# A vision tower on one core: the order of the five engines in the image loop written anew, and the grey image made in place

## The chip, the core and the metric

The kernel runs on one core of one Trainium2 chip. Five engines work side by side there, each through its own list of instructions in the order in which the program wrote them: PE (TensorE, matmuls and transposes by matmul), DVE (VectorE), ACT (ScalarE), POOL (GpSimd) and SP (SyncE, which here does nothing but issue DMAs). They meet at semaphores only. The metric is the device time of one execution, in microseconds (us); lower is better.

## The reference

Eight images of 3 x 256 x 256 go through one edge filter and two transformer layers. After the filter an image is a matrix of 256 tokens (its rows) by 256 channels, float32 throughout:

```python
h = edges(x)                       # grey = 0.2989 R + 0.587 G + 0.114 B; two 3x3 Scharr filters; sum of |.| / 2
h = h + attention(layernorm(h))    # 16 heads of 16, softmax over 256 x 256 scores for each head
h = h + ternary_linear(layernorm(h))           # weight rounded to -1, 0, 1 times a scale
h = h + linear_attention(layernorm(h))         # 16 heads, 64 exp features for queries and keys
h = h + gated_feed_forward(layernorm(h))       # 8-bit fake quantisation; its scale is a maximum over ALL images
```

Because of that last maximum no image can enter the feed-forward before all eight are through the layers ahead of it.

## The kernel before

The program has two parts. `per_image_layers` takes the eight images through everything up to the layernorm ahead of the feed-forward; `gated_feed_forward` does the rest for all of them and isn't touched. An image is 128 partitions by two tiles of 256; every matrix of it lies in SBUF for good or for a pass of the loop.

The first part is a software pipeline written by hand. Each engine has a function `step(i)`, and inside it a fixed list of calls, each for image i plus or minus an offset: on PE, for instance, a step holds softmax attention of image i, the projection and the ternary layer of image i-1 and linear attention of image i-2. `present(i)` says which offsets are real images. `run_steps(engine, step, behind, ahead)` writes the first and last steps out with constants and puts the ones between in a hardware loop. Nothing plans the order: it is the order of the calls in `step`, on each engine apart, and the waits sit inside the called functions. One turn of this pipeline is called a pass below.

The names that matter, in the order in which an image meets them (L0 is softmax attention, L1 linear attention):

- **Grey image.** SP's `load_x` brings the three colour planes into `xin` (one buffer; it waits until the grey image before has been made). ACT's `gray_red` writes 0.2989 R into `gray_r`, which is another name for the tile `ao`; DVE's `gray` adds the other two colours and writes the padded image `gpad`. SP's `write_padded` sends it to DRAM, `read_columns` brings it back as shifted strips into `columns`, and PE's `conv` (L1044) makes the edges with the filter bands `wconv`. DVE's `make_bands` has built the bands from the taps once, at the start.
- **Tokens and QKV.** ACT's `edge_maps`, DVE's `tokens`, then a layernorm: `norm_stats` (DVE), `rstd_of` (POOL), `norm_apply` (DVE). PE turns the tokens (L1029) and multiplies by the weights: `queries_keys` (L1066) and `value_product` (L1074). ACT's `biased` adds the bias; that of the L0 keys has been scaled once by DVE's `scale_key_bias`, which waits for the whole of the first QKV load (`qkv_in[0]`: weights, key bias, value bias).
- **Splitting.** Scores are formed in bfloat16 from three parts of each float32 number. ACT's `high_parts` makes the first part, DVE's `split_high`, `split_middle` and `split_low` the others. SP's `stack_part` copies the parts into the stacked operands, one DMA for a row of the stack: twelve a pass into `qs0` and `ks0` for L0, six into `qks1` for L1. PE's `row_scores` (L1101) waits for all twelve: `pe.wait_ge(stack_in[0], b * N_STACK[0] + N_STACK[0])`.
- **Softmax attention.** `row_scores` gives the maxima (`score_max` on DVE), these go back as three more rows of the operand (`split_max`, `turn_max`, `max_rows`, `send_max`), then `column_scores`, ACT's `softmax_exp` into `pt`, `attend`, `turn_heads`, `normalise`, `turn_normalised`, `project`, `residual`.
- **Linear attention.** `features` (L1155), `query_max` and `key_max`, `key_exp`, PE's `key_values` (L1184), `query_features`, `linear_heads`, and the same tail of turns, `project` and `residual`. POOL's `add_bias` prepares the residuals.
- **Weights.** `early_weights` and `rest_of_weights` are loads. DVE's `weights` prepares the ternary weight and the feature matrix, `empty_rows` and `round_weights` the weights of the feed-forward; each runs once, in the first steps.

Of the kernel before, what the change touches and what calls it, by code (L numbers as in the profile page):

```python
# [140 lines left out]
def per_image_layers(nc, x, scharr, w0, b0, wp0, bp0, wt, w1, b1, wp1, bp1, pm, clip_x, clip_d, wg, wu, wd,  # L141
                     hall, xall, ident, identb, ones, small, stat, wT, wdT, scale, dcols, sig, xmaxs):

    with ExitStack() as ctx:
# [64 lines left out]
        gray_r = ao  # L209
# [131 lines left out]
        def _(sp):  # L341
# [107 lines left out]
            def step(i):  # L449
                here = present(i)  # L450
                if here[1]:
                    send_max(i + 1, 0)
                if here[0]:
                    for pi in range(PARTS):
                        stack_part(i, 1, pi)
                if here[3]:
                    write_padded(i + 3)
                    if first(i + 3):
                        read_columns(i + 3)
                        load_qkv(0, w0, b0)  # L460
                        load_x(i + 4)
                        early_weights()
                    else:
                        read_columns(i + 3)
                if here[2]:
                    for pi in range(PARTS):
                        stack_part(i + 2, 0, pi)
                    if first(i + 1):
                        stack_projection()
                if here[3] and here[4] and not first(i + 3):  # L470
                    load_x(i + 4)
                if here[2] and first(i + 2):
                    rest_of_weights()
                if here[0]:
                    send_max(i, 1)
# [5 lines left out]
        def _(pool):  # L481
# [56 lines left out]
            def step(i):  # L538
                here = present(i)
                if here[0]:  # L540
                    add_bias(i, 0, h0_done)
                if here[-1]:
                    rstd_of(i - 1, 1)
                    rstd_of(i - 1, 2)
                if here[1]:
                    rstd_of(i + 1, 0)
                if here[-1]:
                    add_bias(i - 1, 1, h2_done)
                if here[-2]:
                    rstd_of(i - 2, 3)  # L550
                if here[1]:
                    if first(i + 1):
                        ternary_mean()

            run_steps(nc.gpsimd, step, 2, 1)


        @block.vector
        def _(dve):
# [50 lines left out]
            def gray(b):  # L610
# [6 lines left out]
                v.scalar_tensor_tensor(gray_r[:], xin[:, 2:4, :], GRAY[1], gray_r[:], ALU.mult,  # L617
                                       ALU.add).then_inc(gray_done, 1)
                dve.wait_ge(gray_done, b * 2 + 1)
                v.scalar_tensor_tensor(gpad[:, :, 1:D + 1], xin[:, 4:6, :], GRAY[2], gray_r[:], ALU.mult,  # L620
# [167 lines left out]
            def step(i):  # L788
                here = present(i)
                if here[-2]:  # L790
                    key_max(i - 2, 0)
                if here[-1]:
                    residual(i - 1, 0)
                if here[0]:
                    values(i, 0)
                if here[-1]:
                    norm_stats(i - 1, 1)
                if here[-2]:
                    key_max(i - 2, 1)
                if here[-1]:  # L800
                    norm_apply(i - 1, 1)
                if here[0]:
                    score_max(i, range(0, 4))
                if here[-1]:
                    ternary_residual(i - 1)
                if here[-2]:
                    key_values(i - 2)
                if here[-1]:
                    norm_stats(i - 1, 2)
# [4 lines left out]
                if here[0]:  # L814
                    score_max(i, (5, 6, 7))
# [6 lines left out]
                if here[-1]:  # L822
                    split_high(i - 1, 1)
                if here[1]:
                    norm_apply(i + 1, 0)
                    if first(i):
                        empty_rows()
                        round_weights(0)
                        round_weights(1)
                if here[-1]:  # L830
                    split_middle(i - 1, 1)
                    split_low(i - 1, 1)
                if here[-2]:
                    residual(i - 2, 1)
                    norm_stats(i - 2, 3)
                    norm_apply(i - 2, 3)
                    largest(i - 2)
                if here[2]:
                    gray(i + 2)
                    if first(i + 2):  # L840
                        make_bands()
                        scale_key_bias()
                    if first(i + 1):
                        weights()
                    if first(i):
                        round_weights(2)
                if here[-1]:
                    values(i - 1, 1)
                    query_max(i - 1, 0)
                    query_max(i - 1, 1)  # L850
                    split_max(i - 1, 1)
                if here[0]:
                    normalise(i, 0)
                if here[1]:
                    split_high(i + 1, 0)
                    split_middle(i + 1, 0)
                    split_low(i + 1, 0)

            run_steps(nc.vector, step, 2, 2)


        @block.scalar
        def _(act):
            a = nc.scalar

            def gray_red(b):
                act.wait_ge(x_in, b * 16 + 16)
                if later(b):
                    act.wait_ge(gray_done, b * 2)
                a.activation(gray_r[:], xin[:, 0:2, :], ACT.Copy, scale=GRAY[0]).then_inc(gray_red_done, 1)  # L870
# [29 lines left out]
            def high_parts(b, L):  # L900
                act.wait_ge(qk_f32[L], b * 4 + 4)
# [779 lines left out]
```

## Time and profile before

| | |
|---|---|
| median of 3 runs | 545.24 us (545.16 to 547.15) |
| profiled execution | 545.76 us, of which the span of instructions is 544.0 us |
| PE busy | 412.1 us (76%) |
| DVE busy | 393.7 us (72%) |
| ACT / POOL busy | 242.8 us (45%) / 79.2 us (15%) |
| granted PE clock, mean | 0.895 of full speed |

The eight images end about 477 us into the span; the feed-forward takes the rest. The first 45 us fill the pipeline: PE is idle for most of that time. Between about 130 and 375 us the passes are alike, some 47 us each, and PE is busy for about 43 us of each. Busy shares are means over stages with different limits, so they don't tell which engine holds up a pass; the waits of that stretch do.

### The profile page before, as it was taken

The page shows a single profiled execution, that of the slowest core. Times are in us where ns is not written, and L with a number is a line of the kernel's source. Part 1 is how long each engine was busy: PE and PEld are TensorE (multiplying, and loading weights), DVE is VectorE, ACT ScalarE, POOL GpSimd, SP SyncE. Part 2 cuts the span into 40 slices and gives each one's busy share as a digit, 9 for nine tenths or more (in the row PEclk, how much of TensorE's full clock was granted, in tenths as well). Part 3 has the DMA queues.
Part 4 walks back from the last instruction along what each step waited for, and adds up shares of the span by engine and source line. Part 5 has one row for each costly group of instructions (what it writes and reads, how often), then busy time and mean ns, then how long its engine had stood idle before and what let it go on. Part 6 is the DMA issues. An engine that isn't in the chain of part 4 may idle for free. (4 is left out here: it accounts for less than half of the span.)

```text
span 544.0 us, 9839 instructions
## 1 busy us (share of the span) xinstructions
PE 412.1 (76%) x3740; PEld 289.8 (53%) x3740; DVE 393.7 (72%) x724; ACT 242.8 (45%) x326; POOL 79.2 (15%) x127
## 2 busy tenths in 40 slices
PE   0374498788899699889979988996985845559655
PEld 0152265555677577657756765775754633323233
DVE  1254896849896897889689789868875273279995
ACT  1130264173366337436633843662463403139562
POOL 6000101201010102011110201101010010003326
PEclk9996589899799899989979999998997975769968
DMA  4648425157235605623560560413040040000003
GB/s 111 173 119 259 165 63 138 57 138 172 68 81 122 175 1 137 160 78 80 120 174 0 134 159 23 101 35 104 2 117 3 1 117 2 1 1 0 0 20 135
DMA packets 45089, 48.23 MB, mean 89 GB/s; under 512 B 5634, under 2 KB 38148, under 8 KB 45060
## 3 DMA queue, kind: packets, MB, share of 16 engines
q1 hardware_dynamic: 45006, 47.78, 33.8%
q8 instruction: 19, 0.31, 0.3%
q14 instruction: 10, 0.08, 0.0%
q10 hardware_dynamic: 54, 0.05, 0.0%
HBM read 18.03 MB, written 4.21 MB: 41 GB/s over the span
## 5 line engine op out<-in xcount | busy, mean ns | idle before, releaser
L700 DVE TENSOR_REDUCE negm<-score 128x4 f32<-128x1024 f32 x64 | 75.9, 1219 | 22.1 <-PE score L1101 21.6
L1101 PE MATMUL score<-ks,qs 96*128 96x256 bf16 x256 | 44.4, 319 | 33.3 <-DMA ks<-parts 27.5
L913 ACT ACTIVATE pt<-score 128x1024 f32<-128x1024 f32 x64 | 62.1, 1026 | 14.6 <-PE score L1131 13.9
L1066 PE MATMUL bank<-xt,wqkv 128*128 128x256 f32 x256 | 64.9, 405 | 1.6 <-ACT xt L884 1.6
L1066 PEld LDWEIGHTS bank<-xt,wqkv 128*128 128x128 f32 x256 | 49.5, 201 | 15.5 <-issue 7.7
L1101 PEld LDWEIGHTS score<-ks,qs 96*128 96x128 bf16 x256 | 25.0, 110 | 50.4 <-DMA ks<-parts 30.9
L530 POOL TENSOR_TENSOR hb<-h,bproj 128x512 f32<-128x512 f32 x16 | 20.3, 1271 | 212.2 <-DVE h L744 133.8
L1131 PE MATMUL score<-qs,ks 99*128 99x256 bf16 x256 | 37.2, 285 | 6.7 <-DMA qs<-mt 5.3
L896 ACT ACTIVATE qkf<-bank,bqk 128x256 f32<-128x256 f32 x64 | 26.7, 467 | 32.2 <-PE bank L1066 32.2
L918 ACT ACTIVATE kp<-kp,small 128x1024 f32<-128x1024 f32 x16 | 18.4, 1149 | 44.3 <-DVE kp L715 44.3
L1074 PE MATMUL bank<-wproj,at 128*128 128x256 f32 x128 | 32.8, 401 | 4.5 <-ACT at L955 4.5
L1115 PE MATMUL heads_out<-pt,va 128*32 128x256 f32 x512 | 35.1, 393 | 0.0
L519 POOL TENSOR_TENSOR vare<-mv,small 128x2 f32<-128x2 f32 x32 | 6.3, 195 | 196.8 <-DVE mv L646 196.8
L1131 PEld LDWEIGHTS score<-qs,ks 99*128 99x128 bf16 x256 | 23.4, 101 | 21.2 <-ACT pt L913 6.2
L1044 PE MATMUL heads_out<-columns,wconv 102*32 102x256 f32 x256 | 17.2, 413 | 19.0 <-DMA columns<-padded_gray 19.0
L1074 PE MATMUL bank<-wqkv,xt 128*128 128x256 f32 x128 | 30.4, 380 | 0.5 <-ACT mt L906 0.5
L884 ACT ACTIVATE xt<-bank 128x512 f32<-128x512 f32 x24 | 14.3, 597 | 35.0 <-PE bank L1029 34.9
L1074 PEld LDWEIGHTS bank<-wproj,at 128*128 128x128 f32 x128 | 24.1, 198 | 8.8 <-ACT at L955 5.9
L708 DVE TENSOR_REDUCE negm<-score 128x16 f32<-128x1024 f32 x16 | 18.8, 1220 | 13.6 <-PE score L1155 13.6
L922 ACT ACTIVATE qp<-score,small 128x1024 f32<-128x1024 f32 x16 | 17.1, 1110 | 24.1 <-PE score L1167 24.1
L906 ACT ACTIVATE mt<-bank 48x256 bf16<-48x256 bf16 x16 | 6.0, 377 | 48.1 <-PE bank L1087 48.1
L1614 PE MATMUL gu<-xqT,ffn_wt 128*128 (+1 forms) x96 | 24.3, 401 | 2.7 <-DVE hid L1535 1.5
(162 smaller groups left out, 797.0 us busy)
## 6 DMA issues: line engine op xcount, KB each, us to landing
qks<-parts SPq DMA_DIRECT2D x48, 256.0 KB, 4.3
xin<-in_x SPq DMA_DIRECT2D x8, 768.0 KB, 5.1
columns<-padded_gray SPq DMA_DIRECT2D x24, 256.0 KB
qs<-parts SPq DMA_DIRECT2D x48, 128.0 KB, 2.4
ks<-parts SPq DMA_DIRECT2D x48, 128.0 KB, 2.5
padded_gray<-gpad SPq DMA_DIRECT2D x8, 258.0 KB, 2.6
out_h<-hall SPq DMA_DIRECT2D x8, 256.0 KB, 2.2
wqkv<-in_L_attn_w_qkv SPq DMA_DIRECT2D x1, 768.0 KB, 7.1
```

Source lines behind the costliest of these rows:

```text
L530: g.tensor_tensor(hb[L][:], h[2 * L][:], bproj[L][:].unsqueeze(1).to_broadcast([P, T, D]), ALU.add).then_inc(hb_done[L], 1)
L700: v.tensor_reduce(negm[0][:, t, n:n + 4], score[g % 2][:, :, :].rearrange("p a (b s) -> p (a b) s", b=2), AX.X, ALU.max, negate=True).then ...
L708: v.tensor_reduce(negm[1][:, t, :], feats[t], AX.X, ALU.max, negate=True).then_inc(smax[1], 1)
L896: a.activation(qkf[L][:, j, :], place(f"{'qk'[qk]}{L}")[:, c * S:(c + 1) * S], ACT.Identity, bias=bqk[L][:, j:j + 1], scale=0.25 if qk == ...
L913: a.activation(pt[:, g % 4].rearrange("p h t s -> p h (t s)"), score[g % 2][:, :, :], ACT.Exp).then_inc(exp_done, 1)
L918: a.activation(kp[:, g, :], kp[:, g, :], ACT.Exp, bias=small[:, 4:5]).then_inc(kexp, 1)
L1066: last = mm(dst[:, c * S:(c + 1) * S], wqkv[L][:, kc, col:col + P], xt[:, kc, :], start=(kc == 0), stop=(kc == KC - 1))
L1074: last = mm(dst[:, t * D:(t + 1) * D], lhs[:, kc, t * P:(t + 1) * P], w[:, kc, :], start=(kc == 0), stop=(kc == KC - 1))
L1101: last = mm(dst[:, j // 2, (j % 2) * S:(j % 2 + 1) * S], qs0[0:STACK, n, t * P:(t + 1) * P], ks0[0:STACK, n, :], start=True, stop=True)
L1115: last = mm(o_slots[VW * j:VW * (j + 1), r, :], va[0][:, kt, 4 * r + j, :], pt[:, g % 4, j % 2, kt, :], start=(kt == 0), stop=(kt == T - 1))
L1131: last = mm(dst[:, j, kt * S:(kt + 1) * S], ks0[0:AUG, n, kt * P:(kt + 1) * P], qs0[0:AUG, n, :], start=True, stop=True)
L1614: last = mm(gu[m % GU][:, i, :], wT[i][:, kc, m * P:(m + 1) * P], xqT[:, c, kc * CTOK:(kc + 1) * CTOK], start=(kc == 0), stop=(kc == KC - 1))
```

## The change

Every engine's `step` lists its calls in another order, and several calls move to the neighbouring step with an offset that is one larger or smaller, so that the pipeline of DVE and ACT now reaches over three images back (`run_steps(nc.vector, step, 3, 2)`, `run_steps(nc.scalar, step, 3, 1)`). An image still meets the same functions with the same arithmetic. Besides, `gray_red` writes its product back into `xin`, so `ao` no longer takes part in the grey image and `gray_red` loses its wait for the grey image before. `high_parts` gets a wait: for L0 it starts only when all column scores of the image before have been made.

```diff
-        gray_r = ao
...
             def step(i):                                   # SP
                 here = present(i)
-                if here[1]:
-                    send_max(i + 1, 0)
-                if here[0]:
-                    for pi in range(PARTS):
-                        stack_part(i, 1, pi)
-                if here[3]:
-                    write_padded(i + 3)
-                    if first(i + 3):
-                        read_columns(i + 3)
-                        load_qkv(0, w0, b0)
-                        load_x(i + 4)
-                        early_weights()
-                    else:
-                        read_columns(i + 3)
+                if here[0]:
+                    stack_part(i, 1, 2)
+                if here[2] and first(i + 2):
+                    early_weights()
+                if here[3]:
+                    read_columns(i + 3)
+                if here[3] and first(i + 3):
+                    load_qkv(0, w0, b0)
+                    load_x(1)
...
+                if here[2]:
+                    send_max(i + 2, 0)
+                if here[1]:
+                    stack_part(i + 1, 1, 0)
+                if here[4]:
+                    write_padded(i + 4)
+                if here[1]:
+                    stack_part(i + 1, 1, 1)
...
             def step(i):                                   # DVE
                 here = present(i)
+                if here[1] and first(i + 1):
+                    empty_rows()
...
+                if here[-1]:
+                    normalise(i - 1, 0)
+                if here[1] and first(i + 1):
+                    scale_key_bias()
+                if here[0]:
+                    split_high(i, 0)
+                    split_middle(i, 0)
                 if here[-2]:
                     key_max(i - 2, 0)
+                if here[0]:
+                    split_low(i, 0)
                 if here[-1]:
                     residual(i - 1, 0)
+                    norm_stats(i - 1, 1)
+                if here[0] and first(i):
+                    weights()
...
+                if here[1] and first(i + 1):
+                    make_bands()
                 if here[0]:
                     values(i, 0)
...
+                if here[2]:
+                    gray(i + 2)
                 if here[1]:
                     norm_apply(i + 1, 0)
...
             def gray_red(b):
                 act.wait_ge(x_in, b * 16 + 16)
-                if later(b):
-                    act.wait_ge(gray_done, b * 2)
-                a.activation(gray_r[:], xin[:, 0:2, :], ACT.Copy, scale=GRAY[0]).then_inc(gray_red_done, 1)
+                a.activation(xin[:, 0:2, :], xin[:, 0:2, :], ACT.Copy, scale=GRAY[0]).then_inc(gray_red_done, 1)
...
             def high_parts(b, L):
                 act.wait_ge(qk_f32[L], b * 4 + 4)
+                if L == 0 and later(b):
+                    act.wait_ge(st_ps, b * GROUPS)
                 a.activation(parts[L][:, 0], qkf[L][:], ACT.Copy).then_inc(high[L], 1)
```

**DVE at the start of the program**, behind the first image's grey instructions (`wconv` are the filter bands, `bqk0` the key bias, `h0` the first tokens, `xin`/`gpad` grey image 1). Before:

```order
L572 TENSOR_SCALAR wconv<-diagonal,taps 96x32 x2
L574 SCALAR_TENSOR_TENSOR wconv<-diagonal,taps,wconv 96x32 x4
L754 TENSOR_SCALAR bqk0<-bqk0 128x2
L630 TENSOR_TENSOR h0<-columns 128x512
L642 BN_STATS bst0<-h0 128x6 x2
L644 MEMSET fence 128x1
L646 BN_AGGR mv0<-bst0 128x2 x2
L652 TENSOR_SCALAR xn_tokens<-h0,mv0,rstd0 128x256 x2
L617 SCALAR_TENSOR_TENSOR ao<-xin,ao 128x512
L620 SCALAR_TENSOR_TENSOR gpad<-xin,ao 128x2x256
```

and now:

```order
L585 MEMSET ffn_wdt 64x128
L757 TENSOR_SCALAR bqk0<-bqk0 128x2
L575 TENSOR_SCALAR wconv<-diagonal,taps 96x32 x2
L577 SCALAR_TENSOR_TENSOR wconv<-diagonal,taps,wconv 96x32 x4
L633 TENSOR_TENSOR h0<-columns 128x512
L645 BN_STATS bst0<-h0 128x6 x2
L647 MEMSET fence 128x1
L649 BN_AGGR mv0<-bst0 128x2 x2
L620 SCALAR_TENSOR_TENSOR xin<-xin 128x512
L623 SCALAR_TENSOR_TENSOR gpad<-xin 128x2x256
L655 TENSOR_SCALAR xn_tokens<-h0,mv0,rstd0 128x256 x2
```

The key bias has moved ahead of the six instructions of the bands, the memsets of `empty_rows` stand ahead of both, and grey image 1 has moved ahead of the normalised tokens.

**PE in a pass**, from the L0 keys (`bank0<-xt,wqkv0`) to the first row scores (`heads_out<-columns` is `conv`, `qks1` and `mpart1` belong to linear attention, `ao` and `wproj0` to the tail of softmax attention). Before:

```order
L1066 MATMUL bank0<-xt,wqkv0 128x256 x4
L1141 MATMUL heads_out<-ident,outt 128x128 x8
L1074 MATMUL bank1<-wqkv0,xt 128x256 x4
L1155 MATMUL score0<-pms,qks1 128x64 x16
L1087 MATMUL bank0<-identb,mpart1 128x128 x2
L1029 MATMUL bank0<-ident,ao 128x128 x4
L1155 MATMUL score1<-pms,qks1 128x64 x16
L1074 MATMUL bank0<-wproj0,at 128x256 x4
L1044 MATMUL heads_out<-columns,wconv 32x256 x16
L1101 MATMUL score0<-ks0,qs0 128x256 x4
```

and now:

```order
L1087 MATMUL bank0<-xt,wqkv0 128x256 x4
L1162 MATMUL heads_out<-ident,outt 128x128 x8
L1176 MATMUL score0<-pms,qks1 128x64 x16
L1108 MATMUL bank0<-identb,mpart1 128x128 x2
L1095 MATMUL bank1<-wqkv0,xt 128x256 x4
L1050 MATMUL bank0<-ident,ao 128x128 x4
L1065 MATMUL heads_out<-columns,wconv 32x256 x8
L1095 MATMUL bank0<-wproj0,at 128x256 x4
L1065 MATMUL heads_out<-columns,wconv 32x256 x8
L1176 MATMUL score1<-pms,qks1 128x64 x16
L1122 MATMUL score0<-ks0,qs0 128x256 x4
```

The same nine pieces stand between the two ends; the value product, the projection and one set of features have changed places, and the convolution is in two halves.

**SP in a pass**, from the L1 copies (`qks1<-parts1`) over the grey image (`padded_gray`, `columns`) to the L0 copies (`qs0`, `ks0`) and the next image. Before:

```order
L379 DMA qks1<-parts1 16x8x1024 x6
L358 DMA padded_gray<-gpad 128x2x258
L367 DMA columns<-padded_gray 32x8x256 x3
L333 DMA columns<-padded_gray 3x8x256 x2
L374 DMA qs0<-parts0 16x8x512 x3
L374 DMA ks0<-parts0 16x8x512 x3
L374 DMA qs0<-parts0 16x8x512 x2
L374 DMA ks0<-parts0 16x8x512 x2
L374 DMA qs0<-parts0 16x8x512
L374 DMA ks0<-parts0 16x8x512
L353 DMA xin<-in_x 128x6x256
L404 DMA qks1<-mt1 3x8x256 x2
```

and now:

```order
L357 DMA padded_gray<-gpad 128x2x258
L378 DMA qks1<-parts1 16x8x1024 x3
L366 DMA columns<-padded_gray 32x8x256 x3
L332 DMA columns<-padded_gray 3x8x256 x2
L373 DMA qs0<-parts0 16x8x512 x3
L373 DMA ks0<-parts0 16x8x512 x3
L373 DMA qs0<-parts0 16x8x512 x2
L373 DMA ks0<-parts0 16x8x512 x2
L373 DMA qs0<-parts0 16x8x512
L373 DMA ks0<-parts0 16x8x512
L403 DMA qks1<-mt1 3x8x256 x2
L352 DMA xin<-in_x 128x6x256
```

The padded image is sent in the middle of the L1 copies, and the maxima of linear attention go ahead of the next image's load; the twelve L0 copies stand as before.

## Rows read from the trace of the kernel before

**Rows 1.** Timeline at the start, PE and DVE: start, length, engine, line, instruction, [idle before, releaser].

```profile
18.02 3.64 PE L1044 MATMUL heads_out<-columns,wconv 102*32 102x256 f32 x32 [18.02 <-DMA columns<-padded_gray]
...
10.37 0.86 DVE L574 SCALAR_TENSOR_TENSOR wconv<-diagonal,taps,wconv 96x32 f32<-96x32 f32 x4
20.54 0.17 DVE L754 TENSOR_SCALAR bqk<-bqk 128x2 f32<-128x2 f32 x1 [9.32 <-DMA bv<-in_L_attn_b_qkv]
...
25.80 0.73 DVE L652 TENSOR_SCALAR xn_tokens<-h,mv,rstd 128x256 f32<-128x256 f32 x2 [1.18 <-POOL rstd L521]
...
33.23 0.49 DVE L786 TENSOR_SCALAR wtern<-wtern,stat 128x512 f32<-128x512 f32 x1
...
48.19 9.42 DVE L700 TENSOR_REDUCE negm<-score 128x4 f32<-128x1024 f32 x8 [7.62 <-PE score L1101]
```

**Rows 2.** Five passes by windows: length, busy us (x instructions) of PE, PEld, DVE, ACT, POOL; granted clock, DMA share, GB/s.

```profile
137.03:185.98 48.95, 43.68 (x435) 32.39 (x435) 40.52 (x77) 25.21 (x35) 6.07 (x10) 0.94 0.41 105
185.98:232.91 46.93, 42.54 (x434) 31.65 (x435) 38.77 (x73) 24.35 (x34) 6.07 (x10) 0.96 0.43 108
232.91:280.27 47.36, 43.01 (x435) 31.69 (x435) 39.74 (x75) 24.68 (x34) 6.06 (x10) 0.95 0.43 107
280.27:328.28 48.01, 43.74 (x435) 32.42 (x435) 39.61 (x75) 24.78 (x34) 6.06 (x10) 0.94 0.41 106
328.28:374.54 46.26, 39.74 (x402) 29.49 (x403) 38.40 (x73) 24.18 (x33) 6.05 (x10) 1.00 0.28 70
```

**Rows 3.** PE's timeline in the pass that ends at 232.91.

```profile
211.52 0.60 PE L1029 MATMUL bank<-ident,xn_tokens 128*128 128x128 f32 x4
...
219.33 1.99 PE L1066 MATMUL bank<-xt,wqkv 128*128 128x256 f32 x8
...
224.98 0.66 PE L1029 MATMUL bank<-ident,ao 128*128 128x128 f32 x4 [0.47 <-ACT mt L906]
...
226.41 1.97 PE L1074 MATMUL bank<-wproj,at 128*128 128x256 f32 x8 [0.31 <-ACT at L955]
228.31 1.93 PE L1044 MATMUL heads_out<-columns,wconv 102*32 102x256 f32 x32
232.91 1.19 PE L1101 MATMUL score<-ks,qs 96*128 96x256 bf16 x8 [2.67 <-DMA ks<-parts]
```

**Rows 4.** ACT's timeline in the same pass and just behind it.

```profile
222.23 1.06 ACT L902 ACTIVATE parts<-qkf 128x1024 bf16<-128x1024 f32 x1
...
236.61 0.38 ACT L928 ACTIVATE kvt<-bank 128x256 f32<-128x256 f32 x1 [0.60 <-PE bank L1184]
```

**Rows 5.** SP's timeline: first and last L0 copies of that pass and of image 7.

```profile
223.31 1.85 SPq L374 DMA_DIRECT2D qs<-parts  x3
...
230.41 0.60 SPq L374 DMA_DIRECT2D ks<-parts  x1
...
364.87 1.83 SPq L374 DMA_DIRECT2D qs<-parts  x3
...
371.92 0.60 SPq L374 DMA_DIRECT2D ks<-parts  x1
```

**Rows 6.** DVE's timeline in the pass that ends at 232.91.

```profile
209.84 0.69 DVE L744 TENSOR_TENSOR hall<-bank,hb 128x512 f32 x1 [0.67 <-PE bank L1074]
...
214.49 0.68 DVE L617 SCALAR_TENSOR_TENSOR ao<-xin,ao 128x512 f32<-128x512 f32 x1
...
227.70 1.22 DVE L715 TENSOR_TENSOR kp<-score,negk 128x1024 f32<-128x1024 f32 x1
```

**Rows 7.** The page's DMA issues: loads of an image, count, KB, us to landing.

```profile
xin<-in_x SPq DMA_DIRECT2D x8, 768.0 KB, 5.1
```

**Rows 8.** DVE and POOL about 58 us: the maxima of image 0.

```profile
57.64 1.27 DVE L687 CAST mpart<-negm 128x32 bf16<-128x32 f32 x1
59.17 0.18 DVE L691 CAST mpart<-mres 128x32 bf16<-128x32 f32 x1
...
57.61 1.26 POOL L530 TENSOR_TENSOR hb<-h,bproj 128x512 f32<-128x512 f32 x1 [25.79 <-DMA bproj<-in_L_attn_b_proj]
```

More of the change, by code:

```diff
@@ L801, in step @@
                     norm_apply(i - 1, 1)
+                if here[1] and first(i + 1):
+                    make_bands()
                 if here[0]:
-                    score_max(i, range(0, 4))
+                    values(i, 0)
+                    score_max(i, (0,))
+                    score_max(i, (1,))
+                    score_max(i, (2,))
+                    score_max(i, (3,))
                 if here[-1]:
                     ternary_residual(i - 1)
+                    norm_stats(i - 1, 2)
                 if here[-2]:
                     key_values(i - 2)
-                if here[-1]:
-                    norm_stats(i - 1, 2)
                 if here[0]:
@@ L823, in step @@
                     split_high(i - 1, 1)
+                if here[2]:
+                    gray(i + 2)
                 if here[1]:
                     norm_apply(i + 1, 0)
[L826 to L829, printed above, removed]
                 if here[-1]:
                     split_middle(i - 1, 1)
[L832 to L859, printed above, removed]
+            run_steps(nc.vector, step, 3, 2)
         @block.scalar
@@ L1268, in step @@
                     features(i, -2, 0, 0)
-                    features(i, -2, 0, 1)
                 if here[-1]:
                     attend(i, -1, 3)
+                if here[-2]:
+                    features(i, -2, 0, 1)
                 if here[0]:
@@ L1275, in step @@
                     turn_heads(i, -1, 0)
-                if here[0]:
-                    value_product(i, 0, 0)
                 if here[-2]:
@@ L1280, in step @@
                     turn_max(i, -2, 1)
+                if here[0]:
+                    value_product(i, 0, 0)
                 if here[-1]:
                     turn_normalised(i, -1, 0)
-                if here[-2]:
-                    features(i, -2, 1, 1)
+                if here[1]:
+                    conv(i, 1, 0)
                 if here[-1]:
@@ L1287, in step @@
                 if here[1]:
-                    conv(i, 1, 0)
-                if here[1]:
                     conv(i, 1, 1)
-                if here[0] and first(i - 1):
+                if here[-2]:
+                    features(i, -2, 1, 1)
+                if here[-1] and first(i - 1):
                     turn_weights(i)
                 if here[0]:
-                    row_scores(i, 0, (0, 1))
+                    row_scores(i, 0, (0,))
+                    row_scores(i, 0, (1,))
                 if here[-1]:
```

186 lines of the change are left out of this document (110 added, 76 removed).

## The prediction

> **What bounds the kernel now.** I read the page first: PE busy 76%, DVE 72%, so neither is at its limit everywhere and the stages have to be taken apart. Cutting the span at the first row scores of each image gives five passes of 46.26 to 48.95 us, of which PE is busy 39.7 to 43.7 and DVE 38.4 to 40.5 [rows 2]. The reader should see there that PE comes nearest to filling a pass and still leaves some 4 us. Where these go is read from PE's timeline [rows 3]: 0.47 us before the turn of `ao`, 0.31 us before the projection, and 2.67 us before the first row scores, which wait for the last L0 copy. (The rest is a few short waits that the change leaves in place.)
>
> That last wait is the end of a chain that PE starts itself. The L0 keys end at 219.33 + 1.99 = 221.32 [rows 3]; ACT adds the bias and starts the first bfloat16 part at 222.23, which ends at 223.29 [rows 4]; SP issues its twelve copies from 223.31 to 230.41 + 0.60 = 231.01 [rows 5]; the row scores start at 232.91 [rows 3]. So 11.6 us pass from the keys to the row scores, 7.7 of them for twelve issues in one queue, and PE has only 230.24 - 221.32 = 8.9 us of other work, its two short waits included, to put beside them. From the row scores back round to the next keys PE is the limit. A pass is therefore PE's work from row scores to keys plus those 11.6 us.
>
> At the start of the program the chain is another one: the first convolution starts at 18.02, when its columns have arrived [rows 1], and everything for image 0 follows from it, one engine after the other, up to the maxima at 48.19.
>
> **The change part by part, at the start.** (1) The filter bands. Before, DVE made them early; the last four of their six instructions start at 10.37 and take 0.86 us, 0.215 each, so all six take 1.29. The key bias came behind them and waited 9.32 us for the value bias to land, until 20.54 [rows 1]. Now the key bias stands ahead of the bands, so they are done at 20.54 + 0.17 + 1.29 = 22.0, and `conv` of image 0 needs them. The loads that the key bias waits for are issued at the same places of SP's list as before, ahead of all that was moved there, so I don't expect them earlier. The convolution starts at 22.0 in place of 18.02: +4.0 us. Nothing of image 0 lies beside that wait; `edge_maps`, tokens, layernorm, QKV, copies and row scores all come behind. `empty_rows`, which now stands ahead, fits into the 9.32 us.
>
> (2) Grey image 1 now stands ahead of the normalised tokens of image 0. Two instructions of 0.68 [rows 6] and their gap make 1.4 us; DVE was idle for 1.18 there, waiting for POOL [rows 1]. +0.2.
>
> (3) `weights` moves from that idle stretch to a place behind `split_low` of image 0. It ends at 33.23 + 0.49 = 33.72 and starts behind the tokens (25.80 + 0.73) and the grey image (1.4), so it takes 5.8 us, DVE's wait for POOL included. It lands in the 7.62 us for which DVE waited before its first maxima at 48.19 [rows 1]; the values' addition of about 0.7 was done ahead of that wait and comes behind `weights` now, so about 1.1 us of cover are left: 0. Without cover it would be up to 5.8.
>
> (4) `round_weights` loses `empty_rows` and gets grey image 2 ahead of it: off the path, 0. The four `early_weights` loads are first needed by (3), more than 10 us after they are issued.
>
> **In the passes.** (5) PE: the value product now stands between the turn of the maxima and the turn of `ao`, half a convolution (0.97) between that turn and the projection. So the waits of 0.47 and 0.31 go. But both lie inside the 8.9 us between keys and row scores, and the chain over ACT and SP isn't shorter: what goes there is added to the wait for the copies, 2.67 + 0.78 = 3.45. Per pass 0.
>
> (6) The padded image and the columns leave earlier. `gray` stood at 214.49 [rows 6] and moves ahead of the L1 split, so the columns are read in front of the L0 copies by a wide margin. Does that speed the twelve copies? Image 7 has no columns to read in its pass, and its twelve copies took from 364.87 to 372.52, 7.65 us, against 7.70 [rows 5]. So 0; the bounds are 0 and the whole wait, 2.67 + 0.78 a pass, and I take the row that shows it.
>
> (7) `split_low` now stands behind the first `key_max`. The two had the same order of ends before, the other way round: the pair ends at 227.70 + 1.22 = 228.9 [rows 6], and the two copies that need `split_low` are the last, issued only from 229.8 on. 0; under a microsecond of cover.
>
> (8) Grey ahead of the L1 split delays the residual of linear attention, which PE needs before it turns the next tokens, since both use one PSUM bank. It started at 209.84 after 0.67 of idle [rows 6]; with 1.4 in front it ends at 209.84 - 0.67 + 1.4 + 0.69 = 211.3, and the turn starts at 211.52 [rows 3]. 0, but with 0.2 us of cover; if it fails, some tenths in each of seven passes.
>
> (9) Added waits. `high_parts` waits for the column scores of the image before; PE has made those before it turns to the L0 queries of the next image. Queued behind it on ACT are the maxima and the heads, and SP's copies wait for it: 0, up to 0.1 a pass. `gray_red` now meets its image right after the load: SP issues that behind the L0 copies and two small DMAs, at about 232.6, and 5.1 us later [rows 7] it is there, at 237.7; ACT may be blocked until then, 0.6 more for the work. Behind it in ACT's queue stands the copy of `kvt` (236.61 before [rows 4]), which would go at 238.4. PE reads it only behind four groups of row scores (1.19 for two), the product of keys and values, the ternary product (1.97, like the projection) and the query features, by my estimate from such rows some 7 to 8 us behind 232.91 [rows 3]. 0, with about 2 us of cover.
>
> (10) POOL's additions of the bias move away from each other. At the start one of them held DVE up: a cast of 0.18 took 1.27 beside a POOL addition of 1.26 [rows 8]. Both follow the L0 copies of image 0 and move together, so I leave that as it is. The Trainium skill ("SBUF — State Buffer", section "Who interferes with whom") says that VectorE's two-port instructions, casts among them, and GpSimd share a pair of ports, and whoever starts first holds it for a whole instruction; the trace agrees. By that rule an addition that starts a little earlier or later than the cast gives the 1.1 us back, and my sum would be 548.4.
>
> **Sum.** On the profiled execution (545.76, span 544.0): +4.0 + 0.2 and the rest 0, so 549.96; it lies 0.52 above the median, so against the median 545.24 + 4.2 = 549.4. I say 549.5.
>
> **Unknown: PE's clock.** In four of the five passes the row scores after the wait ran partly at 1.2 GHz: mean granted clock 0.94 to 0.96; the pass without a fall has 1.00 and is the shortest, 46.26, although it lacks only one convolution (1.93), which lies beside the wait. Against it the five lost 2.69 + 0.67 + 1.10 + 1.75 + 0 = 6.2 us [rows 2]. With PE's wait at 3.45 that can be more. Bounds: all five as the shortest, -6.2; all as the longest, 5 x 2.69 - 6.2 = +7.2. I take no change, since the wait of before already let it fall in four of five.
>
> **Rivals.** *A: falls of the clock in every pass.* A longer wait before the row scores lets the clock drop each time, and longer. For it: the four passes. Against: PE's idle time in a pass is the same, only gathered. At 2.2 us in each of five, 11 - 6.2 = +4.8: 554. The Trainium skill ("TensorE: Matmul & The Clock Gate", section "HAM oscillation — how this bites in real kernels") describes it: a wait for a DMA in every turn of a loop puts each burst behind it at the slow clock. By that rule this case would be likelier than the row scores' clock alone makes it.
>
> *B: the start is made up.* The 4.2 us are an image's latency; if what lies between row scores 0 and row scores 1 were bound by something that doesn't move (loads, the rounding of weights), image 1 would be no later. Against: DVE waits for PE at the end of that stretch. For: the clock may rise earlier in the QKV of image 0, and the cast of (10) may come free. Worth 2 to 4 us: 546 to 547.5, within the noise.
>
> *C: faster.* The L0 copies end earlier, because nothing else is in SP's queue and the DMA rings in front of them, and with the two short waits gone PE can use it. Place: the wait of 2.67 before the row scores in the six passes that read columns; it decides from 0.7 us a pass, where 6 x 0.7 pays for the start. At 1.5 a pass 9 - 4.2 = 4.8 are gained: 540.5. Against it stands image 7's copies in (6).
>
> That the change doesn't do what it says: in place or not, `xin` is one buffer and its load still waits for the grey image before, so nothing is fetched earlier; only the tile `ao` is set free, and grey moves.
>
> **Chances.** Forecast (548 to 552) 0.47; A 0.15; B 0.20; C 0.15; something unseen in the passes, slower, 0.03. A change of under 0.5% (2.7 us) can't be told from none here. Faster by more than that 0.15, within 0.21, slower 0.64. The range that should hold 8 of 10 is 543 to 554; the forecast's own is 548 to 552.
>
> **What would show it.** Right: `conv` of image 0 starts at about 22 behind DVE's bands, the first row scores at 51; no waits of 0.47 and 0.31 in the passes, 3.4 before the row scores; passes of 46 to 49. Wrong: bands that end before 19; first row scores of image 1 no later than before; twelve copies in clearly under 7.6 us; or waits of PE for `bank` at the turn of the tokens (8) or of ACT for `xin` that reach PE (9).

## The result and the profile after

The kernel after takes 552.35 us (median of 4 runs, 551.33 to 555.68), the one before 546.1 (4 runs, 545.16 to 547.15): ratio 1.0135, 95% interval 1.0102 to 1.0167. It is slower, as forecast. The rise is 6.25 us where I gave 4.2, and 552.35 lies just above the forecast's own range of 548 to 552, inside the wider one of 543 to 554. Medians here and below are of all runs of a kernel; a ratio and its interval leave out single slow runs (over 1.5% above the fastest of the same kernel), so a ratio need not be the quotient of two medians. The profiled execution took 551.53 us with a span of 549.7, against 545.76 and 544.0.

The start of the kernel after, PE and then DVE, to be read against [rows 1]:

```profile
21.66 3.64 PE L1065 MATMUL heads_out<-columns,wconv 102*32 102x256 f32 x32 [21.66 <-DVE wconv L577]
...
51.51 1.89 PE L1122 MATMUL score<-ks,qs 96*128 96x256 bf16 x8 [9.37 <-DMA ks<-parts]
...
20.13 0.17 DVE L757 TENSOR_SCALAR bqk<-bqk 128x2 f32<-128x2 f32 x1 [10.78 <-DMA bv<-in_L_attn_b_qkv]
...
20.66 0.86 DVE L577 SCALAR_TENSOR_TENSOR wconv<-diagonal,taps,wconv 96x32 f32<-96x32 f32 x4
...
30.19 0.73 DVE L655 TENSOR_SCALAR xn_tokens<-h,mv,rstd 128x256 f32<-128x256 f32 x2 [0.61 <-POOL rstd L524]
...
52.58 8.29 DVE L703 TENSOR_REDUCE negm<-score 128x4 f32<-128x1024 f32 x7 [3.91 <-PE score L1122]
```

What released the first convolution has changed from a DMA to DVE's bands, and it comes 3.64 us later. The normalised tokens are 4.39 later, so another 0.75 was lost between the two. The first row scores are later by 4.39 as well (47.12 before). The last row is the place that `weights` moved into: 3.91 us of idle time are left there.

The five passes after, columns as in [rows 2], and their sum:

```profile
140.99:188.63 47.64, 43.21 (x434) 32.17 (x435) 39.31 (x75) 24.76 (x34) 6.02 (x10) 0.93 0.41 108
188.63:236.50 47.87, 43.28 (x435) 32.20 (x435) 39.44 (x75) 24.82 (x35) 6.02 (x10) 0.93 0.43 107
236.50:284.30 47.80, 43.24 (x434) 32.19 (x435) 39.45 (x75) 24.77 (x35) 6.02 (x10) 0.93 0.43 106
284.30:332.19 47.89, 43.23 (x435) 32.19 (x435) 39.66 (x76) 25.05 (x35) 6.03 (x10) 0.93 0.43 106
332.19:379.63 47.44, 41.12 (x403) 31.41 (x403) 37.86 (x73) 22.97 (x32) 6.02 (x10) 0.93 0.27 68
sum 238.64, PE 214.07 PEld 160.16 DVE 195.72 ACT 122.36 POOL 30.11; mean PE 42.81 PEld 32.03 DVE 39.14 ACT 24.47 POOL 6.02
```

The reader should look at the granted clock: 0.93 in every pass, where before it was 0.94 to 1.00 [rows 2]. The passes have become equal. The means hide how long each fall lasts. Around the row scores of image 3, cut into three stretches by the granted clock (the figure behind POOL), the kernel after and then the one before:

```profile
182.00:187.00 5.00, 3.17 (x40) 2.00 (x38) 4.89 (x10) 2.17 (x2) 0.61 (x2) 1.00 0.74 198
187.00:193.60 6.60, 4.97 (x79) 3.91 (x80) 5.07 (x7) 1.85 (x3) 1.50 (x2) 0.50 0.54 161
...
182.00:187.10 5.10, 1.45 (x19) 1.04 (x12) 4.56 (x11) 1.74 (x3) 1.91 (x3) 1.00 0.61 152
187.10:190.40 3.30, 3.30 (x73) 2.56 (x72) 1.88 (x2) 1.49 (x3) 0.00 (x0) 0.51 0.48 168
```

0.50 is the lower of the clock's two levels, 1.2 GHz of 2.4. Read in quarters of a us, PE had it for 6.8 us around each of the five row scores of the kernel after, and in the kernel before for 6.8, 3.4, 3.4, 6.8 and 0: 34 us in all against 20.

So the 5.7 us of span are: 140.99 - 137.03 = 3.96 up to the row scores of image 2 (of the 4.39, 0.4 has been made up), 238.64 - 237.51 = 1.13 in the five passes (237.51 is the sum of the lengths in [rows 2]), and (549.7 - 379.63) - (544.0 - 374.54) = 0.61 behind them.

PE, then SP, DVE, ACT in the pass that ends at 236.50, to be read against [rows 3 to 6]:

```profile
227.90 0.60 PE L1050 MATMUL bank<-ident,ao 128*128 128x128 f32 x4
...
229.44 1.99 PE L1095 MATMUL bank<-wproj,at 128*128 128x256 f32 x8
...
236.50 1.89 PE L1122 MATMUL score<-ks,qs 96*128 96x256 bf16 x8 [3.49 <-DMA ks<-parts]
...
226.90 1.85 SPq L373 DMA_DIRECT2D qs<-parts  x3
...
234.03 0.60 SPq L373 DMA_DIRECT2D ks<-parts  x1
...
213.89 0.68 DVE L747 TENSOR_TENSOR hall<-bank,hb 128x512 f32 x1
...
241.18 0.63 ACT L879 ACTIVATE xin<-xin 128x512 f32<-128x512 f32 x1 [1.31 <-DMA xin<-in_x]
241.72 0.36 ACT L939 ACTIVATE kvt<-bank 128x256 f32<-128x256 f32 x1
```

The waits ahead of the turn of `ao` and of the projection are gone, the one before the row scores is 3.49, and the first eight of these products take 1.89 us; they take 1.05 where the clock has not fallen (below). The copies take 234.03 + 0.60 - 226.90 = 7.73 us, against 7.70 before.

### The profile page after: what moved, and what is told of

Same layout as the page of the kernel before. It is cut to its first block and busy times, and to the rows that moved or that the text cites. A ratio compares the mean times of both kernels' runs of the same rounds, so it can differ in the third digit from the quotient of the medians.

```text
span 549.7 us, 9769 instructions
## 1 busy us (share of the span) xinstructions
PE 413.9 (75%) x3740; PEld 292.7 (53%) x3740; DVE 393.7 (72%) x724; ACT 242.8 (44%) x326; POOL 80.5 (15%) x127
## 5 line engine op out<-in xcount | busy, mean ns | idle before, releaser
L1122 PE MATMUL score<-ks,qs 96*128 96x256 bf16 x256 | 46.0, 331 | 39.5 <-DMA ks<-parts 32.6
L1087 PE MATMUL bank<-xt,wqkv 128*128 128x256 f32 x256 | 63.2, 397 | 1.6 <-ACT xt L893 1.6
L1122 PEld LDWEIGHTS score<-ks,qs 96*128 96x128 bf16 x256 | 26.5, 115 | 54.4 <-DMA ks<-parts 33.9
L1065 PE MATMUL heads_out<-columns,wconv 102*32 102x256 f32 x256 | 18.4, 416 | 21.7 <-DVE wconv L577 21.7
L676 DVE TENSOR_TENSOR qkf<-qkf,parts 128x1024 f32<-128x1024 f32 x16 | 19.6, 1225 | 12.2 <-ACT parts L913 11.7
L943 ACT ACTIVATE outt<-heads_out 128x1024 f32<-128x1024 f32 x16 | 16.3, 1021 | 25.0 <-PE heads_out L1136 21.0
L1176 PEld LDWEIGHTS score<-pms,qks 96*128 96x128 bf16 x512 | 19.4, 102 | 12.5 <-DMA qks<-parts 5.8
```

What stands on the lines that cost most here:

```text
L676: v.tensor_tensor(qkf[L][:], qkf[L][:], parts[L][:, 0], ALU.subtract).then_inc(rest[L], 1)
L1087: last = mm(dst[:, c * S:(c + 1) * S], wqkv[L][:, kc, col:col + P], xt[:, kc, :], start=(kc == 0), stop=(kc == KC - 1))
L1122: last = mm(dst[:, j // 2, (j % 2) * S:(j % 2 + 1) * S], qs0[0:STACK, n, t * P:(t + 1) * P], ks0[0:STACK, n, :], start=True, stop=True)
L1176: last = mm(dst[:, n // 8, (n % 8) * NF:(n % 8 + 1) * NF], qks1[0:STACK, n // 2, qk, n % 2, t * P:(t + 1) * P], pms[0:STACK, :], start=Tru ...
```

## The experiments

Times are medians; each ratio is against runs of the kernel before made on the same chip. The experiments ran on several chips, so they are compared with each other by their ratios. The kernel after stands at 1.0135 (1.0102 to 1.0167).

**Key bias behind the bands again.**

```diff
-                if here[1] and first(i + 1):
-                    scale_key_bias()
...
                     make_bands()
+                    scale_key_bias()
```

> The kernel after, with the key bias scaled behind the bands again on VectorE, as before; nothing else. Theory (the start is the loss, and little of it is made up): the convolution of image 0 starts near 18 us instead of 21.66, the first row scores near 47.5 instead of 51.51, and the whole is 3.4 to 4.4 us shorter than the kernel after (552.35): 548 to 549 us. Rival (the start would be made up behind, and the order of the passes is the loss): the first row scores come 4 us earlier, but the end does not: 551 us or more.

548.82 us, ratio 1.0084 (1.0045 to 1.0122). The theory's number: 0.51% come back, but with a wide interval that touches that of the kernel after. Its trace is clear; PE there:

```profile
18.24 3.64 PE L1064 MATMUL heads_out<-columns,wconv 102*32 102x256 f32 x32 [18.24 <-DMA columns<-padded_gray]
...
48.24 1.89 PE L1121 MATMUL score<-ks,qs 96*128 96x256 bf16 x8 [9.03 <-DMA ks<-parts]
```

**Key bias ahead of the bands, in the kernel before.**

```diff
+                        scale_key_bias()
                         make_bands()
-                        scale_key_bias()
```

> The kernel before, with the key bias scaled ahead of the bands on VectorE and nothing else: this one part of the change alone. Theory: the convolution of image 0 at 21.5 to 22 us and the whole 3.4 to 4.4 us above 546.1: 549.5 to 550.5 us. Rival (the start is made up behind, by image 1 or by a calmer clock): 546 to 547.5 us.

549.8 us, ratio 1.0072 (1.0048 to 1.0096): 3.9 us by this one swap. The rival, that the start would be made up, falls. The convolution now waits for the bands:

```profile
21.29 3.64 PE L1044 MATMUL heads_out<-columns,wconv 102*32 102x256 f32 x32 [21.29 <-DVE wconv L574]
```

**TensorE's order of before, in the kernel after.** Its `step` on `nc.tensor` is taken over whole from the kernel before, with the smaller differences in it (row and column scores in pairs again); the core:

```diff
+                if here[0]:
+                    value_product(i, 0, 0)
                 if here[-2]:
                     features(i, -2, 1, 0)
                     turn_max(i, -2, 1)
-                if here[0]:
-                    value_product(i, 0, 0)
...
+                if here[-2]:
+                    features(i, -2, 1, 1)
+                if here[-1]:
+                    project(i, -1, 0)
                 if here[1]:
                     conv(i, 1, 0)
-                if here[-1]:
-                    project(i, -1, 0)
```

> The kernel after, with TensorE's order of before (value product and features, and features and convolution, in their old places). Theory (the wait before the row scores is the rest of a pass, and waits are only gathered there): the small waits of 0.3 to 0.5 us come back, the one before the row scores falls from 3.45 to 2.6 to 2.9, and the time stays within 0.7 us of 552.35. Rival (one long wait makes the granted clock fall in every pass, two shorter ones in some only): 2 to 4 us shorter, 548.5 to 550.5, with passes in which the clock stays at 1.00.

549.04 us, ratio 1.0062 (1.0036 to 1.0088): below the kernel after, with intervals apart. My own theory of that moment, that gathered waits cost nothing, falls, and the rival's number stands. The waits are as the theory expected (2.67 to 2.84 before the row scores), and the clock is as the rival did: 1.00 in two of the five passes, 0.94 to 0.96 in the others. The first two, and the sum:

```profile
143.09:188.98 45.89, 41.18 (x435) 30.53 (x435) 39.22 (x75) 24.87 (x34) 6.04 (x10) 1.00 0.44 112
188.98:236.10 47.12, 42.54 (x434) 31.82 (x435) 39.41 (x75) 25.00 (x35) 6.03 (x10) 0.96 0.44 109
...
sum 232.92, PE 208.21 PEld 155.62 DVE 195.21 ACT 122.96 POOL 30.16; mean PE 41.64 PEld 31.12 DVE 39.04 ACT 24.59 POOL 6.03
```

Only 10 us are left at the lower level here, against 34 in the kernel after. One trace proves little, since the sum varies from execution to execution. But the eight traces in which these passes can be compared do not overlap: 238.64, 239.24 and 239.10 us with TensorE's new order (the kernel after, the first experiment, and the new order in the kernel before, below), and 232.92 to 237.53 with the old one, 236.0 in the mean. What is priced here is the order of PE as a whole. That the clock carries it is the reading of these traces, not a separate test.

**Both undone.** The two edits above together, in the kernel after.

> The kernel after with two parts undone: TensorE's order of before, and the key bias scaled behind the bands. Theory (these two parts hold the whole loss, one of 3 to 4 us at the start, one of 3 us by the clock): first row scores near 47.5 us, waits of 2.7 before the row scores, 545 to 546.5 us, as the kernel before. Rival (the orders of VectorE, ScalarE and the queue cost time of their own): 547.5 us or more.

546.21 us, ratio 0.9984 (0.9957 to 1.0011), the time of the kernel before. So the rest of the new order (ACT, POOL, SP, the remainder of DVE, grey in place) costs or gains nothing that can be measured here: the interval reaches from 2.3 us faster to 0.6 slower. Against the kernel with TensorE's order alone undone the bias is worth 0.78% (the two intervals allow 0.25 to 1.31), and against the one with the bias alone undone TensorE's order is worth 1.0%.

**Grey later on DVE, in the kernel after.**

```diff
                     largest(i - 3)
+                if here[1]:
+                    gray(i + 1)
...
-                if here[2]:
-                    gray(i + 2)
```

> The kernel after, with both grey instructions of VectorE moved back behind the largest values of a pass, as before, instead of ahead of the normalised tokens. Theory (what stands ahead of the normalised tokens and of the second residual lengthens each turn by 0.2 to 0.3 us, 7 times, and the first by 0.4): 1.5 to 2.5 us shorter, 550 to 551 us. Rival (other work covers it, the row scores wait longer instead): within 0.5 us of 552.35.

579.51 us, ratio 1.0595 (1.0545 to 1.0644): both theories wrong by 27 us. SP and PE in one pass show why:

```profile
219.23 1.89 SPq L378 DMA_DIRECT2D qks<-parts  x3
229.68 0.39 SPq L357 DMA_DIRECT2D padded_gray<-gpad  x1
230.20 2.15 SPq L378 DMA_DIRECT2D qks<-parts  x3
...
235.69 1.03 PE L1176 MATMUL score<-pms,qks 96*128 96x64 bf16 x16 [4.39 <-DMA qks<-parts]
```

In SP's new list the write of the padded image stands between the L1 copies. When grey is late, the write waits for it, the copies behind wait with it, and PE waits 4.39 us for copies whose data had long been split: DVE ended the last part at 222.97, and the copies left from 230.20 on. Grey's place on DVE and the write's place on SP belong together; I had weighed them one by one.

**TensorE's new order, in the kernel before.** The exchange the other way round.

> The kernel before with TensorE's new order and nothing else: this one part of the change alone. Theory (one gathered wait of 3.4 us makes the granted clock fall in every pass, where 2.7 us and two small ones did so in some): passes of 47.5 to 48 us, the whole 2 to 4 us above 545.9: 548 to 550 us. Rival (gathering the waits costs nothing): 545.4 to 546.6 us.

552.27 us, ratio 1.0094 (1.0063 to 1.0126). More than the theory said, and not by the clock alone: in image 1's pass half the convolution now stands ahead of the projection, and grey is still late there, so PE waits for the columns and runs on at the lower clock:

```profile
85.21 1.93 PE L1044 MATMUL heads_out<-columns,wconv 102*32 102x256 f32 x16 [2.75 <-DMA columns<-padded_gray]
87.07 3.78 PE L1074 MATMUL bank<-wproj,at 128*128 128x256 f32 x8
```

In the kernel before, that projection took 1.97 us and the columns were waited for 0.37. Of the 6.7 us by which this profiled span is longer than that of the kernel before, 3.94 lie ahead of image 2's row scores. So it prices no single cause. It does show that in image 1's pass the new order of PE needs the early grey.

**Grey in place alone, in the kernel before.** The wait in front of this line goes too, and DVE's `gray` uses `xin` in place of `gray_r`.

```diff
-                a.activation(gray_r[:], xin[:, 0:2, :], ACT.Copy, scale=GRAY[0])...
+                a.activation(xin[:, 0:2, :], xin[:, 0:2, :], ACT.Copy, scale=GRAY[0])...
```

> The kernel before with the grey image made in place in the input tile and nothing else: this part of the change alone. Theory (no engine works more or less by it, and the wait that goes on ScalarE was none): the time of before, 545 to 547 us. Rival (the next image's load now waits for the grey's last instruction as before, but ScalarE's red part no longer waits, and the grey comes earlier): 1 to 2 us shorter.

545.22 us, ratio 1.0008 (0.9986 to 1.003): nothing, as the theory said.

**Twelve unread products in the wait, kernel after.**

```diff
-                if groups[0] == 0:
-                    pe.wait_ge(stack_in[0], b * N_STACK[0] + N_STACK[0])
                 for g in groups:
...
+                    if g == 0:
+                        for _ in range(0 if first(b) else 12):
+                            mm(dst[:, 0, 0:S], ident[:], wqkv[0][:, 0, 0:S], start=True, stop=True)
+                        pe.wait_ge(stack_in[0], b * N_STACK[0] + N_STACK[0])
```

> The kernel after, and in the wait before the row scores of images 1 to 7 twelve products of 128x128 by 128x256 in f32 whose result nobody reads (0.24 us each at the full clock by the trace, 2.9 in all, in the bank that the row scores are about to overwrite). Nothing else changes, the copies end when they did. Theory (TensorE's long idle makes the granted clock fall, and the fall makes each pass 1.5 to 2 us longer): the first row scores of each image take 1.05 us instead of 1.89, the granted clock of the passes is 0.98 to 1.00, and the time 6 to 11 us below 552.35: 541 to 546 us. Rival (the clock's fall costs nothing, since the wait or other engines make a pass 47.5 us long anyway): within 1.5 us of 552.35.

552.11 us, ratio 1.0142 (1.0108 to 1.0175). The number is the rival's, but the experiment was badly sized, and the trace says so:

```profile
95.69 5.34 PE L1120 MATMUL score<-wqkv,ident 128*128 128x256 f32 x24
```

Each product is two records of 0.22 us; twelve fill 5.34 us where 3.45 were free (1.11 for image 1). The clock stayed at 1.00 in the five passes, and these sum to 235.59 (from 148.79 to 384.38), 3.05 less than in the kernel after in spite of the surplus. But they begin 7.8 us later: 1.3 of that was there before any product ran (first row scores at 52.83), and most of the rest is the surplus in images 1 and 2. The whole says nothing, and the passes point to the theory.

**Seven, from image 2 on.** As above, with `7` in place of `12` and none for image 1.

> The kernel after, and seven products that nobody reads in the wait before the row scores of images 2 to 7 (the trace of the twelve gave 0.445 us for each, two records, and 5.34 us in all, more than the wait of 3.45; seven take 3.12). Nothing else changes. Theory (the clock's fall, and not the wait itself, is what the gathered wait costs): granted clock 1.00 in the passes from image 2 on, passes of 45.4 to 46.2 us instead of 47.4 to 47.9, the five together 7 to 12 us shorter than 238.6, and 541 to 546 us in all. Rival (a pass is 47 us by other waits at either clock): the products fill the wait and nothing else moves, 550.5 us or more.

541.45 us, ratio 0.991 (0.9887 to 0.9933). PE in one pass:

```profile
229.94 3.27 PE L1120 MATMUL score<-wqkv,ident 128*128 128x256 f32 x14
233.55 1.05 PE L1124 MATMUL score<-ks,qs 96*128 96x256 bf16 x8 [0.34 <-DMA ks<-parts]
```

Two of its five passes by windows, and the sum of the five:

```profile
188.02:233.55 45.53, 44.18 (x449) 33.01 (x449) 38.69 (x73) 23.91 (x34) 6.04 (x10) 1.00 0.46 112
233.55:279.67 46.12, 44.19 (x449) 33.01 (x449) 39.50 (x75) 24.82 (x35) 6.03 (x10) 1.00 0.45 110
...
sum 230.00, PE 218.85 PEld 164.26 DVE 195.66 ACT 122.29 POOL 30.19; mean PE 43.77 PEld 32.85 DVE 39.13 ACT 24.46 POOL 6.04
```

The last copy is issued as late after the keys as without the products (9.79 us against 9.80), the order is unchanged, PE does more work, and the five passes are 238.64 - 230.00 = 8.6 us shorter: 1.7 a pass. The row scores take 1.05 us in place of 1.89. That is the price of the clock's falls in the kernel after, against none at all. The Trainium skill ("TensorE: Matmul & The Clock Gate", section "HAM oscillation — how this bites in real kernels") describes a loop that waits for a DMA in every turn and is throttled in every turn; these traces agree, with 0.93 in five passes out of five beside a wait of 3.4 to 3.65 us.

**A shorter wait: high parts in two halves**, with the bias behind the bands and `split_low` ahead of `key_max`.

```diff
+            def high_half(b, qk):
+                act.wait_ge(qk_f32[0], b * 4 + 2 * qk + 2)
...
                     biased(i, 0, 0)
+                    high_half(i, 0)
```

> The kernel after with the key bias behind the bands, and: ScalarE rounds the high parts of layer 0 in two halves, the queries' as soon as they have their bias, so that their three copies can leave before the keys are done; the low parts are split ahead of the key maxima. Theory (the twelve copies end each pass, and SP issues them one behind another): they start 2 us earlier, the wait before the row scores falls from 3.5 to about 1.5 us, the clock no longer falls in every pass, and the time is 10 to 13 us below the 548.8 of the same kernel without the halves: 536 to 539 us. Rival (another wait takes its place, that for VectorE's split parts or for the maxima): 546 to 549 us.

542.76 us, ratio 0.9934 (0.9904 to 0.9963). Both were partly right. The copies start earlier and the wait falls (to 1.6 to 1.9 in three of the five passes, 2.0 and 3.0 in the others), but a second one appears, for DVE's key maxima:

```profile
226.77 0.61 PE L1130 MATMUL score<-ks,qs 96*128 96x256 bf16 x4 [1.59 <-DMA ks<-parts]
228.61 1.04 PE L1130 MATMUL score<-ks,qs 96*128 96x256 bf16 x4 [1.23 <-DVE kp L720]
```

**The same with TensorE's order of before.**

> As the kernel with the halves, with TensorE's order of before as well. Theory (shorter wait, and the rest of it in two pieces): the wait before the row scores below 1 us, 0.3 to 0.5 us waits ahead of it, the granted clock 1.00 through most passes, 1 to 4 us below the halves alone: 533 to 537 us. Rival (with a wait of 1.5 us the clock holds in either order): the same as the halves alone, within 0.5%.

539.03 us, ratio 0.9858 (0.9824 to 0.9893): the lowest ratio of all, ahead of both kernels, though short of the 533 to 537 expected; its interval touches that of the seven products. The wait for DVE took part of the gain here too:

```profile
226.73 0.61 PE L1130 MATMUL score<-ks,qs 96*128 96x256 bf16 x4 [1.38 <-DMA ks<-parts]
228.20 0.61 PE L1130 MATMUL score<-ks,qs 96*128 96x256 bf16 x4 [0.86 <-DVE kp L720]
```

The five passes sum to 232.94, no less than with TensorE's old order alone in the kernel after (232.92). What this kernel gains on that one lies ahead of the passes: they begin at 134.33 in place of 143.09, and the first row scores at 46.37 in place of 52.77.

**Both key maxima in a row**, to take that second wait away (values ahead of the normalisation, on PE the keys' products ahead of the turn of tokens).

```diff
                     key_max(i - 2, 0)
+                    key_max(i - 2, 1)
...
-                if here[-2]:
-                    key_max(i - 2, 1)
```

> The fastest kernel so far (halves, TensorE's order of before, key bias behind the bands), with both key maxima of VectorE in a row ahead of the residual, the values ahead of the normalisation, and on TensorE the keys' products with the values ahead of the turn of tokens. Theory (the wait of 0.4 to 0.9 us of the second row scores for the key maxima goes): 0.5 to 0.9 us per pass, six times, 534 to 536.5 us against 539.0. Rival (the turn of tokens comes later by as much and is waited for): within 0.5% of 539.

546.44 us, ratio 1.0064 (1.003 to 1.0097): worse by 2.1%, about 11 us. The wait for `kp` is gone and two others stand in its place, in a profiled execution of 551.09, one of four runs at 550 to 552 (the other eight took 544.8 to 547.0):

```profile
233.51 1.71 PE L1213 MATMUL bank<-kp,va 128*32 128x64 f32 x64 [1.06 <-DVE va L673]
235.69 1.12 PE L1058 MATMUL bank<-ident,xn 128*128 128x128 f32 x4 [0.47 <-DVE xn L657]
```

## Why the prediction was right, and where it was not

- **(1), the bands.** Right in kind and size: 22.0 expected, 21.66 measured, because the value bias landed 0.4 earlier. Done alone it costs 0.72%. Undone it gives 0.51% back (with a wide interval), and 0.78% beside TensorE's old order.
- **(2), grey ahead of the tokens.** Mis-sized: 0.2 expected, 0.75 measured. I counted DVE's time alone. POOL made its two small instructions meanwhile, and beside DVE's grey (28.19 to 29.58) they took 0.47 and 1.17 us instead of 0.20 and 0.71, so DVE still waited 0.61 behind its grey, where I had it go on at once. The kernel after, then before:

```profile
28.43 0.47 POOL L522 TENSOR_TENSOR vare<-mv,small 128x2 f32<-128x2 f32 x1 [18.24 <-DVE mv L649]
28.98 1.17 POOL L524 TENSOR_TENSOR rstd<-vare,small 128x2 f32<-128x2 f32 x1
...
24.77 0.20 POOL L519 TENSOR_TENSOR vare<-mv,small 128x2 f32<-128x2 f32 x1 [14.58 <-DVE mv L646]
25.05 0.71 POOL L521 TENSOR_TENSOR rstd<-vare,small 128x2 f32<-128x2 f32 x1
```

  In the traces of the first, third and fourth experiment, which keep grey in that place, the same two take 0.47 to 0.48 and 1.16 to 1.17. That the start came out at 3.96 by image 2 against the 4.2 of the sum is partly luck: 0.34 too much in (1), 0.55 too little here, and 0.43 made up behind.
- **(3).** Right: `weights` took 4.4 us, not 5.8, and 3.91 of idle time remain.
- **(5).** The waits moved as worked out (3.45 expected; 3.42 to 3.65). "Per pass 0" was wrong, and it failed together with the next term.
- **Unknown: PE's clock.** This is the step that failed: "I take no change, since the wait of before already let it fall in four of five". The number of falls went only from four to five in the profiled executions, but only two of those four were as long as all five are now (20 us at the lower level before, 34 now). These two executions put that at 1.13 us; TensorE's old order in the kernel after gives 0.73% back, 4.0 us, and 0.72% and 0.73% together are about the whole 1.35%. In the kernel after, with waits of 3.4 to 3.65 us, the passes stood at 0.93 each time; with TensorE's order of before, and 2.7 to 2.8, at 0.94 to 1.00.
- **(6) to (10).** Right: copies 7.73 us; the residual at 213.89 ahead of a turn that doesn't wait; the image arrives at 241.18 and holds ACT 1.31 us, which PE doesn't feel; the cast beside POOL's addition moved to the second cast, which took 1.12 us, so the 1.1 us were not given back.
- **Rivals.** A came on top of the start, as I had priced it: its 554 is the forecast's 549.4 with 4.8 more for the passes, and the measurement lies between the two. I gave them separate chances as if only one could hold; in fact A held in part. The seven products show its mechanism. Against no fall at all a pass costs 1.7 us, not 2.2, and the 4.8 stand beside the 4.0 that TensorE's order is worth, or the 1.13 of the two traces. B falls (0.4 of 4.39 made up by image 2). C falls with (6).

Open: the 0.61 us behind the passes, how much of the 0.73% is the clock and how much the rest of TensorE's order, and why the clock falls in one pass and not in the next, or for twice as long. The length of the wait alone doesn't say it. With TensorE's old order in the kernel after, a wait of 2.77 us had no fall and one of 2.71 had one; a wait of 3.65 us in the kernel before had 3.4 us at the lower level behind it, and the waits of 3.42 to 3.65 in the kernel after had 6.8 each. Not tried: the products in the kernel before, or in the fastest one.

## What to carry to other kernels

On an engine that works in order, an instruction with a long wait and no hurry (here the key bias) must not stand ahead of one that the first result needs. The price is the part of the wait that reaches beyond the moment at which everything else was ready: here 3.64 us of a wait of 10.78. Waits gathered in one place are not the sum of their parts: look at the granted clock of the passes, and price its fall by keeping TensorE busy in that wait with products that nobody reads, sized by the trace. Before moving a producer, look at where the transfer that waits for it stands in its queue, and at what is queued behind.

## What the runs showed of the hardware

Unread products in a wait made the program 2% faster than the same program without them. POOL's two instructions on 128x2 elements took 1.64 us instead of 0.91 beside DVE instructions with two inputs in SBUF, which took no longer than alone (0.66 and 0.69). With waits of like length before them (3.65 and 3.46 us), row scores were followed by 3.4 us at the lower clock in one kernel and met 6.8 in the other. One f32 product of 128x128 by 128x256 is two records, 0.445 us together in the run with twelve and 0.467 in that with seven.
